# Identity products in the planned idle places of TensorE

## What was changed

Where the simulation finds TensorE idle for 800 ns or more before its next job, or before a barrier, `fill` puts an item `keep_clock` into TensorE's order. It is a run of products of the identity with itself, 128x128 in float32, written to a PSUM bank that the simulation holds free. Nobody reads them. Their number is the planned gap less 150 ns, divided by 110 ns, for gaps under 2 us, and 0.8 of that for longer ones. The simulated time of the jobs behind them is not changed, and no fill stands before the first job.

```diff
+FILL, FILL_GAP = 110, 800
...
+    def fill(self, until):
+
+        gap = until - self.idle_at[PE]
+        count = int((gap - 150) * (1.0 if gap < 2000 else 0.8) / FILL)
+        free = [b for b in range(8) if self.free_at[b] <= self.idle_at[PE] and (b != VALUE or ("phase", 1) not in self.ended)]
+        if gap >= FILL_GAP and self.idle_at[PE] and free:
+            key = ("keep_clock", len(self.filler), count)
+            b = min(free, key=lambda b: self.free_at[b])
+            self.bank[key + (0,)] = (b, self.fills[b])
+            self.filler.append(key)
+            self.put(PE, key)
...
                     if engine == PE and len(banks) < len(self.pools[key]):
                         continue
+                    if engine == PE:
+                        self.fill(now)
...
     def barrier(self, n):
         self.settle()
+        over = max(self.idle_at[engine] for engine in (PE, DVE, SCA, GPS)) + HOP
+        self.fill(over)
+        self.idle_at[PE] = max(self.idle_at[PE], over - HOP)
         for engine in (PE, DVE, SCA, GPS):
             self.put(engine, ("phase", n))
-        self.ended["phase", n] = max(self.idle_at[engine] for engine in (PE, DVE, SCA, GPS)) + HOP
+        self.ended["phase", n] = over
...
+            def keep_clock(n, count):
+                b, f = place["keep_clock", n, count, 0]
+                e.wait_ge(read[b], f)
+                for _ in range(count):
+                    e.matmul(psum[:, b, 0:P], ident[:], ident[:], start=True, stop=True)
```

More of the change, by code:

```diff
@@ L88, in __init__ @@
         self.nth = {engine: {} for engine in ENGINES}
-        self.kinds = {}
+        self.kinds, self.filler = {}, []
         self.fills, self.free_at = [0] * 8, [0.0] * 8
@@ L1808, in wo_in @@
                 i.then_inc(filled[b], 1)
-            does = {"turn": turn, "logits": logits, "expert": expert, "proj": proj, "zgate": zgate, "rate_clip": rate_clip, "krow": krow_in,
+            does = {"turn": turn, "keep_clock": keep_clock, "logits": logits, "expert": expert, "proj": proj, "zgate": zgate, "rate_clip": rate_clip, "krow": krow_in,
                     "conv_in": conv_in, "reverse": reverse, "state": state, "toeplitz": toeplitz, "conv_out": conv_out, "mixc": mixc, "gated": gated, "phase": phase,
```

## The computation

```python
x = x + 0.5 * moe(layernorm(x))          # 8 experts, top 1, softmax gate
x = x + ssm(layernorm(x))                # state space layer as a causal convolution, gated, projected
x = x + 0.5 * moe(layernorm(x))          # the same expert weights
x = x + 0.5 * mlp(layernorm(x))          # w1, w2 -> silu * linear -> gelu(h1) -> gelu(h2) -> w3, ternary weights
x = x + attention(layernorm(x))          # 16 heads of 8, rotary, causal, Wq Wk Wv Wo
x = x + 0.5 * mlp(layernorm(x))          # the same mlp weights

def attention(x):
    q, k, v = rope(proj(Wq)), rope(proj(Wk)), proj(Wv)
    scores = einsum('bhqd,bhkd->bhqk', q, k) / sqrt(8)
    attn = softmax(where(causal, scores, -inf))
    return einsum('bhqk,bhkd->bhqd', attn, v) @ Wo.T
```

## Where the time went without the edit

| what | value |
|---|---|
| time, median of 3 runs | 921.82 us |
| the profiled execution: time, span | 921.8 us, 920.0 us |
| TensorE (PE) busy | 817.0 us, 89% of the span |
| VectorE, ScalarE, GpSimd busy | 635.5, 523.4, 204.9 us |
| mean granted clock of TensorE | 0.931 |
| share of the chain that ended last on PE | 74% |

### One profiled run, no edit

The page is one execution under the profiler, slowest core; times in us unless marked ns, Lnnn a source line. Parts: engine busy times, 40 slices in busy tenths (PEclk is TensorE's granted clock), DMA queues, the critical chain, the costliest instruction groups (busy, mean ns, idle before and its releaser), DMA issues.

```text
span 920.0 us, 14160 instructions
## 1 busy us (share of the span) xinstructions
PE 817.0 (89%) x4616; PEld 405.4 (44%) x4616; DVE 635.5 (69%) x1489; ACT 523.4 (57%) x1080; POOL 204.9 (22%) x276
## 2 busy tenths in 40 slices
PE   1986689479799898699999999999999998889998
PEld 1542365257567453244333333333333332147776
DVE  4876379374755799388896988899888881027463
ACT  2564225267556353266643666665567677748675
POOL 2799438450343122012000000000000000004030
PEclk9997779789999898599996999999999999989999
DMA  5201310010026113101300000000000000000000
GB/s 187 68 1 58 115 58 13 0 50 2 1 63 162 51 45 72 24 11 42 66 13 13 2 14 14 2 14 15 1 1 1 1 1 2 0 2 2 24 2 24
DMA packets 20548, 28.42 MB, mean 31 GB/s; under 512 B 3753, under 2 KB 14777, under 8 KB 20025
## 3 DMA queue, kind: packets, MB, share of 16 engines
q1 hardware_dynamic: 18578, 26.49, 10.1%
q10 hardware_dynamic: 864, 0.73, 0.2%
q0 software_dynamic: 1024, 0.13, 0.1%
HBM read 19.98 MB, written 4.34 MB: 26 GB/s over the span
## 4 chain that ended last, share of the span: by engine, by line
PE 74%; POOL 7%; DVE 7%; issue 5%; ACT 3%; DMA 3%; SPq 0%; ACTq 0%; DVEq 0%; POOLq 0%
PE psum L1669 17%; PE psum L1780 16%; PE psum L1742 14%; PE psum L1763 13%; ACT prob L1196 2%; DVE mpart L1479 2%; PE psum L1557 2%; PE psum L1726 2%; DMA qs_early<-mrow 2%; PE psum L1765 2%; PE psum L1744 1%; PE psum L1538 1%; POOL rest L915 1%; POOL X L926 1%; POOL normed L935 1%
## 5 line engine op out<-in xcount | busy, mean ns | idle before, releaser
L1196 ACT ACTIVATE prob<-psum 128x512 f32<-128x512 f32 (+3 forms) x640 | 297.5, 536 | 196.6 <-PE psum L1763 107.5
L1479 DVE TENSOR_REDUCE mpart<-psum 128x1 f32<-128x512 f32 (+3 forms) x640 | 351.5, 603 | 69.9 <-PE psum L1742 35.1
L1780 PE MATMUL psum<-prob,vaug 128*9 128x512 f32 (+3 forms) x1280 | 157.4, 545 | 0.2 <-DVE cu L1506 0.2
L1669 PE MATMUL psum<-hidH,fw 128*128 128x512 f32 x288 | 117.3, 407 | 4.1 <-issue 3.6
L1669 PE MATMUL psum<-hidL,fw 128*128 128x512 f32 x288 | 114.1, 396 | 0.0
L1763 PE MATMUL psum<-qs_early,ks_early 74*128 74x512 bf16 (+3 forms) x224 | 79.0, 389 | 12.3 <-DMA qs_early<-mrow 11.1
L1742 PE MATMUL psum<-ks_early,qs_early 72*128 72x512 bf16 (+1 forms) x224 | 82.4, 394 | 6.0 <-DVE mpart L1479 4.2
L1454 DVE TENSOR_TENSOR hidL<-fg,hidH 128x512 fp32r<-128x512 f32 x64 | 44.0, 691 | 61.1 <-ACT hidH L1157 61.1
L1742 PE MATMUL psum<-ks_early,qs_late 72*128 72x512 bf16 (+1 forms) x224 | 76.1, 359 | 0.3 <-DVE mpart L1479 0.3
L1763 PE MATMUL psum<-qs_late,ks_early 74*128 74x512 bf16 (+3 forms) x224 | 70.2, 359 | 3.3 <-ACT prob L1196 2.4
L1557 PE MATMUL psum<-mw,XT 128*128 128x512 f32 x128 | 67.4, 608 | 0.0
(11 more groups left out here) (175 smaller groups left out, 1251.2 us busy)
## 6 DMA issues: line engine op xcount, KB each, us to landing
fraw<-in_mlp_w SPq DMA_DIRECT2D x11, 256.0 KB, 2.8
fw<-fraw SPq DMA_DIRECT2D x11, 256.0 KB, 2.6
qs_early<-part_rows SPq DMA_DIRECT2D x24, 96.0 KB
ks_early<-part_rows SPq DMA_DIRECT2D x6, 384.0 KB
qs_late<-part_rows SPq DMA_DIRECT2D x24, 96.0 KB
ks_late<-part_rows SPq DMA_DIRECT2D x6, 384.0 KB
rope<-in_rope SPq DMA_DIRECT2D x8, 256.0 KB, 4.1
part_rows<-qparts SPq DMA_DIRECT2D x12, 128.0 KB, 2.6
```

The source lines that it names most:

```text
L1196: e.activation(prob[:, slot, lo:CH], psum[:, b, lo:CH], ACT.Exp, scale=SCALE).then_inc(read[b], 1)
L1479: e.tensor_reduce(mpart[:, s % 2, hh, t, k:k + 1], psum[:, b, 0:n], AX.X, ALU.max).then_inc(read[b], 1)
L1669: m = e.matmul(psum[:, b, :], wt, act, start=i == 0, stop=i == n - 1)
L1780: i = e.matmul(psum[32 * hh:32 * hh + DK + 1, b, lo:CH], vaug[:, k, G * g + hh, :], prob[:, slot, lo:CH], start=k == 0, stop=last, skip_gr ...
```

## A guess before measuring

The prediction took TensorE to be on most of the chain, so its clock matters; 922 us plus 30 us of fill overrun less 20 us from full clock gave about 932 us, range 907 to 962 us.

## Timing with the edit

Run time went up by 1.2%.

The changed kernel takes 932.77 us, the median of 4 runs (929.11 to 934.53); the kernel before takes 921.4 us (919.75 to 922.18) beside it. The ratio is 1.0121, with a 95% interval of 1.0087 to 1.0154: slower by about 11 us. The profiled execution is the fastest of the four (929.11 us, span 927.3 us), 7.3 us over the span of before.

A forecast was written before the change was run, and what follows sets the result against it.

The forecast's parts named there:

- The fill overruns its gap: In TensorE's idle places: a fill lasts 2.5 times its planned gap, 2.0 times where the factor 0.8 applies.
- About 90 us of products, and an overrun of 30 us on the path: Over all fills: 45 us of planned gaps become 90 us of products; two thirds of the 45 us overrun delay the path.
- A full clock gives back about 20 us, and only in the four stretches with a low clock: Behind TensorE's idle places, clock 0.50 to 0.70: full clock there wins back about 20 us of some 45 us of work.
- Net about +10 us, at 932 us.: Whole kernel: 922 us plus 30 us of overrun less 20 us of gain, about 932 us.
- The other side, real gaps about twice as long as the planned ones,: At the fills: they end in time and nearly all of 20 us is kept, 904 us; chance of faster 0.28.
- Before the stretch at 379.5 us, where a transfer makes the real gap long, the fill fits and only the gain is left: At the wait before 379.5 us: a transfer makes the real gap longer than planned, so the fill costs nothing; no separate size.

## Review

### Why the prediction was right

The main cause, stated outright: the products last more than twice as long as the plan counts, outlast the idle places they were put in, and hold up the work on the path; by the timelines that costs some 15 us, and the warmer clock gives back some 9. With nothing changed but the plan's length of one product, 250 ns for 110 ns, the kernel took 916.94 us, 0.62% under the kernel before; with 110 ns it took 932.77 us, 1.21% over it.

- *The fill overruns its gap* was the prediction's main step, and it held. 305 products that were planned to last 33.6 us lasted 74.5 us. The size was a little too high: 0.27 us for one was read from a group of four, in which the end of the last counts in full. A long run, 54 products in 12.32 us at full clock, needs 0.23 us each. Where the plan takes 0.8 of the gap, the run so lasts about 1.6 times the gap and not twice: 54 products stand for a gap of at most 7.7 us (55 x 110 / 0.8 + 150 ns). At the slow clock one still took up to 0.42 us (six in 2.55 us).
- *About 90 us of products, and an overrun of 30 us on the path* was too high. The products were 74.5 us. The kernels that plan 110 ns and 250 ns for a product lie 932.77 - 916.94 = 15.8 us apart, overrun and clock together. The timeline of the kernel after shows a similar overrun in three places: 6.4 us at the second group of transposes, 9.7 - 4.3 = 5.4 us at the first product on the state rows, and 3.7 us at the transposes whose tokens were ready at 128.73 us, about 15.5 us in all. A fourth overrun was off the path: behind the first barrier the transposes came 3.2 us later still, but the first MLP product was only as late as the expert products had been, since the other engines waited for GpSimd there. Of the 25.0 us of waits for tokens that were counted as places for fills, 14.0 us is the wait at the start, where none stands.
- *A full clock gives back about 20 us, and only in the four stretches with a low clock, at 80.5, 172.5, 379.5 and 816.5 us,* was too high as well, and the time came back elsewhere. In the kernel after, the lateness shrinks by 2.8 us behind the first long fill (6.4 to 3.6 us) and by about 6.3 us between the state rows and the last expert product (9.7 + 3.7 - 7.1), some 9 us. The kernel whose products about fit is 4.4 us faster net (921.32 - 916.94), with one fill that still ends 3 us late, and its trace locates the gain in one stretch: 53.8 us for 59.6 us from the first product on the state rows, at 109 us, to the last expert product. At 80.5 us the clock rose from 0.58 to 0.85 and nothing came back: the transposes there wait for VectorE in both kernels (1.94 us before, 1.28 us after) and are 3.3 us late, no less than the work ahead of them.
- *Net about +10 us, at 932 us.* The measured net is +11.4 us between the medians and 7.3 us between the profiled executions. Both terms were about twice too large, 30 us for some 15.5 and 20 us for some 9, and so their difference came out right; that closeness is luck. The sign rests on the length of one product: with 250 ns for 110 ns in the plan it turns.
- *The other side, real gaps about twice as long as the planned ones,* was the wrong way round in three of the four long places. Fills of 46, 54 and 23 products stand for planned gaps of at least 6.5, 7.6 and 3.3 us (products x 110 / 0.8 + 150 ns); the kernel before waited 4.32, 6.74 and 1.81 us there. Only the wait for the flag was longer, 9.78 us for 7.6 us. So a part of the overrun is the plan's gaps and not its length of a product: at 110 ns each the 46 products would still have taken 5.1 us where 3.8 us were left (18.09 to 21.90 us), and the 23 products 2.5 us where 1.6 us were left (127.15 to 128.73 us).
- *Before the stretch at 379.5 us, where a transfer makes the real gap long, the fill fits and only the gain is left* was wrong. No fill stands there: TensorE still waits 9.18 us for a transfer of the row maxima, with no product in the wait, and the clock behind it is 0.50. The timeline of the kernel after shows that the two fills nearby had ended over 10 us before the work behind the transfer:

```profile
369.66 2.45 PE L1673 MATMUL psum<-ident 128*128 128x128 f32 x20
...
372.97 1.50 PE L1673 MATMUL psum<-ident 128*128 128x128 f32 x12
...
384.91 0.61 PE L1787 MATMUL psum<-qs_early,ks_early 74*128 74x512 bf16 x1 [9.18 <-DMA qs_early<-mrow]
```

- *Other causes.* The order of the plan behind the second barrier, which the change also moved, costs nothing that can be measured: with the changed plan, its banks and its waits, and no products, the kernel took 921.87 us. The loss comes from long and short runs alike: 929.04 us with the three longest alone (154 products), 925.39 us with the eighteen others alone (151).

The Trainium skill, page "TensorE: Matmul & The Clock Gate", section "What's actually happening", says that the throttled state is the default and that activity releases it. The traces agree: a group of four transposes takes 1.08 us behind 4.32 us of idle time and 0.60 us behind a fill.

What stays open is how much more the fill could bring with counts fitted to the measured waits; it wasn't tried.

### What to carry to other kernels

Work that only keeps a clock up must end before the work behind it is ready, because TensorE works the products in the planned order and that work stands behind them: size it by the measured time of one piece in a long run, at the slow clock too, and rather a little short. Here a fill that ended 1.2 us early still kept the clock up; one that ended 6.4 us late cost more than the 2.8 us that came back behind it. A plan's gaps are not the chip's gaps: look in the trace whether each fill's end lies before its successor's input lands, and whether the longest real waits have a fill at all.

### What was not expected of the hardware

The profile's clock column can miss the first microseconds. The windows of the kernel before give full clock between 11.5 and 23 us:

```profile
11.50:23.00 11.50, 3.93 (x17) 3.46 (x18) 7.75 (x31) 5.46 (x8) 2.07 (x2) 1.00 0.66 210
```

The durations say half: four transposes take 1.08 us at 22.01 us and 0.60 us in the kernel after behind the fill, and the first six products of a fill, at 14.89 us, take 2.55 us, 0.42 us each, for 0.23 us later on. So the cost of a cold start is read from durations, not from that column.

With products of the true length the clock was not safe either. The first long fill of that kernel, at 18.02 us, ran its 20 products in 7.48 us, 0.37 us each, and still held up its transposes by 3 us, as its timeline shows:

```profile
18.02 7.48 PE L1673 MATMUL psum<-ident 128*128 128x128 f32 x40
21.22 1.11 DVE L1276 TENSOR_SCALAR xn<-X,meanvar,rstd 128x128 f32<-128x128 f32 x4
25.34 0.60 PE L1556 MATMUL psum<-ident,xn 128*128 128x128 f32 x4
```

A length measured at full clock was too short for this fill, which started cold. The planned gap was too long there as well: 20 products of 250 ns are 5.0 us, and 4.3 us were left (18.02 to 22.33 us).
